# The attention and FFN stage of a fused four-stage kernel, with sums by a ones column, casts on ScalarE and another order of work

**Trace summary.** One profiled execution on the slowest core, in us unless ns is written; L12 is line 12 of the kernel. 1 busy time (PEld: TensorE's weight loads), 2 busy tenths in 40 slices (PEclk: granted clock), 3 DMA queues, 4 the chain that ended last, 5 costly groups with the idle time before them and its releaser, 6 DMA issues.

```text
span 1933.6 us, 47843 instructions
## 1 busy us (share of the span) xinstructions
PE 1622.7 (84%) x15285; PEld 1505.0 (78%) x15286; DVE 1520.4 (79%) x2934; ACT 897.9 (46%) x1652; POOL 873.6 (45%) x794
## 2 busy tenths in 40 slices
PE   2999999999848888898988889888888988676796
PEld 1988898888838888887888888888878887665695
DVE  5888878888758888888888888888888887465574
ACT  1555545455424444444444445444454544343464
POOL 0555555555454454545445454444545442143332
PEclk9999999999969999999999999999999998799997
DMA  7322122221152323223233322333333230122221
GB/s 211 110 82 90 44 90 87 82 92 41 49 137 53 66 65 65 60 53 65 61 65 65 65 60 54 63 63 65 64 61 65 55 65 6 52 73 72 71 74 49
DMA packets 234883, 135.85 MB, mean 70 GB/s; under 512 B 155727, under 2 KB 223081, under 8 KB 234345
## 3 DMA queue, kind: packets, MB, share of 16 engines
q1 hardware_dynamic: 234857, 135.53, 30.1%
HBM read 106.64 MB, written 28.84 MB: 70 GB/s over the span
## 4 chain that ended last, share of the span: by engine, by line
DVE 27%; PE 25%; issue 23%; POOL 14%; SPq 6%; DMA 2%; DVEq 1%; ACT 1%; POOLq 0%; ACTq 0%
POOL stage L1746 8%; PE ps L345 7%; PE ps L346 6%; PE ps L347 6%; DVE hid_h L1286 5%; DVE stage L1453 4%; DVE shared L1443 3%; SPq L416 2%; POOL rstd L1667 2%; PE ps L736 2%; DVE amax L1458 2%; POOL xm L1753 2%; SPq L406 2%; DVE hid_l L1281 2%; DVE shared L1416 1%
## 5 line engine op out<-in xcount | busy, mean ns | idle before, releaser
L1281 DVE TENSOR_TENSOR hid_l<-hid,hid_h 128x512 fp32r<-128x512 f32 x319 | 283.8, 890 | 82.8 <-ACT hid_h L1102 58.5
L1767 POOL TENSOR_TENSOR stage<-stage,amax 128x1024 f32<-128x1024 f32 x64 | 125.3, 1958 | 286.5 <-DVE amax L1458 286.5
L345 PE MATMUL ps<-xh,wc_hi 128*128 128x256 f32 x720 | 216.3, 300 | 38.5 <-DVE xl L1281 21.8
L345 PE MATMUL ps<-wb_hi,hid_h 128*128 128x256 f32 x512 | 168.4, 329 | 60.5 <-DVE hid_l L1281 60.5
L345 PE MATMUL ps<-wc_hi,hid_h 128*128 128x256 f32 (+1 forms) x680 | 201.1, 296 | 20.9 <-DVE hid_l L1281 20.9
L346 PE MATMUL ps<-xl,wc_hi 128*128 128x256 f32 x720 | 206.8, 287 | 0.0
L347 PE MATMUL ps<-xh,wc_lo 128*128 128x256 f32 x720 | 206.7, 287 | 0.0
L1667 POOL TENSOR_TENSOR rstd<-vare,minus_half 128x2 f32<-128x2 f32 x99 | 70.9, 716 | 276.5 <-DVE vare L1303 276.4
L346 PE MATMUL ps<-wc_lo,hid_h 128*128 128x256 f32 (+1 forms) x680 | 195.0, 287 | 0.0
L347 PE MATMUL ps<-wc_hi,hid_l 128*128 128x256 f32 (+1 forms) x680 | 194.9, 287 | 0.0
L345 PEld LDWEIGHTS ps<-xh,wc_hi 128*128 128x128 f32 x720 | 141.0, 196 | 62.2 <-DVE xl L1281 22.5
(11 more groups left out here) (268 smaller groups left out, 5299.2 us busy)
## 6 DMA issues: line engine op xcount, KB each, us to landing
stage<-fside_Bx16xSxS SPq DMA_DIRECT2D x128, 256.0 KB, 5.0
ada<-emb_dram SPq DMA_DIRECT2D x128, 128.0 KB, 2.9
xin<-x SPq DMA_DIRECT2D x144, 64.0 KB, 2.1
l_out<-yout SPq DMA_DIRECT2D x35, 256.0 KB, 2.3
shared<-l_out SPq DMA_DIRECT2D x35, 256.0 KB, 2.7
out<-stage SPq DMA_DIRECT2D x140, 64.0 KB, 1.9
stage<-L_cond_Wi SPq DMA_DIRECT2D x8, 1024.0 KB, 5.0
stage<-L_cond_Wo SPq DMA_DIRECT2D x8, 1024.0 KB, 7.5
```

Source lines behind the costliest of these rows:

```text
L345: pe.matmul(o, lhs[0], rhs[0], start=first, stop=False)
L1281: return dve.tensor_tensor(out_t, whole, high.bitcast(F32), ALU.subtract)
L1767: pool.tensor_tensor(v, v, amax[:, p, :].rearrange("q (h o) -> q h o", o=1).to_broadcast([P, NH, S]), ALU.subtract).then_inc(s["b_sub"], 1)
```

**Starting point.**

| | before |
|---|---|
| time, median of 3 (lowest to highest) | 1938.82 us (1936.69 to 1939.77) |
| profiled execution: time, span | 1935.41 us, 1933.6 us |
| granted TensorE clock, mean share of full speed | 0.945 |
| PE (matmul) busy | 1622.7 us, 84% |
| DVE (VectorE) busy | 1520.4 us, 79% |
| ACT (ScalarE) busy | 897.9 us, 46% |
| POOL (GpSimd) busy | 873.6 us, 45% |
| chain that ended last | DVE 27%, PE 25%, issue 23%, POOL 14% |

**Reference program.**

```python
# 1: a feed-forward expert per sequence (one of 8), residual, layer norm
# 2: attention and FFN
x = _ln(src) * (1.0 + scale) + shift
q = (x @ Wq + bq) ...; k = (x @ Wk + bk) ...; v = (x @ Wv + bv) ...      # 16 heads of 16
scores = einsum('bhqd,bhkd->bhqk', q / sqrt(HEAD_DIM), k) + attention_bias
scores = where(src_mask, -inf, scores)
probs = softmax(scores, axis=-1)
ctx = einsum('bhqk,bhkd->bhqd', probs, v)
x = x + (ctx @ Wo + bo)
h = _ln(x) * g2 + beta2
x = x + (_gelu2(h @ W1 + b1) @ W2 + b2)                                 # D_FF = 1024
# 3: a gated response
pooled = hidden_states.mean(axis=1)
h1 = relu(pooled @ gate_w1.T + gate_b1)
strength = sigmoid(h1 @ gate_w2.T + gate_b2) * sigmoid(safety_score)
response = ((hidden_states @ basis) @ basis.T[:, :R]) @ resp_w.T + resp_b + safety_bias
x = hidden_states + strength * response
# 4: one of three feed-forward branches per sequence, residual, layer norm
```

**Change tried.**

- The sums of the softmax are no longer taken by VectorE. The values have a 17th column of ones for each head, so the product of probabilities and values has the sum beside the context, and VectorE takes the reciprocal of that column. The product is in one PSUM bank per half, and each half is scaled by itself.
- The cast of the FFN's hidden pairs moves from VectorE (`split_hidden`) to ScalarE (`b_act_high`), between the activations; VectorE takes the remainders only.
- The bias of the response enters by two matmuls with a constant matrix `taps` and bias rows in two parts (high and low), in place of an addition on VectorE (`b_correct`); the output is computed from PSUM.
- GpSimd's addition of the second bias to the residual (`b_base2`) waits for the second row normalisation.
- The inverse root of the first norm (`b_root1`) goes ahead of the subtraction of the maxima on GpSimd, and its statistics go to the front of the step on VectorE.
- Queries are computed behind keys, values and the output projection, in two halves in two banks, each with its own semaphore step; scores begin with the first half. The order of the pieces in `b_step` changes on TensorE, VectorE, ScalarE and GpSimd.

```diff
@@ -234,7 +235,9 @@
         prob_t = part(4 * PAIRS * KC * P).rearrange("p (n r q) -> p n r q", r=4, q=P)
         km = part(KC * 2 * TQ).rearrange("p (c h t) -> p c h t", c=KC, h=2)
         qt = part(KC * TQ).rearrange("p (c t) -> p c t", c=KC)
-        vblk = part(PAIRS * 2 * D).rearrange("p (a b d) -> p a b d", a=PAIRS, b=2)
+        vflat = part(PAIRS * 2 * NH * VW)
+        vblk = vflat.rearrange("p (a b g n) -> p a b g n", a=PAIRS, b=2, g=NH // 2)
+        vhead = vflat.rearrange("p (a b g h n) -> p a b g h n", a=PAIRS, b=2, g=NH // 2, h=2)
...
             scores = ps[:, 0:4, :]
-            q_ps, k_ps, v_ps = bank(0, "p (c n) -> p c n", c=KC), bank(1, "p (c n) -> p c n", c=KC), \
-                bank(2, "p (a n) -> p a n", a=PAIRS)
+            k_ps, v_ps = bank(1, "p (c n) -> p c n", c=KC), bank(2, "p (a n) -> p a n", a=PAIRS)
             xT7 = bank(7, "p (c n) -> p c n", c=KC)
-            pv_ps = bank(4, "p (a n) -> p a n", a=PAIRS)
+            pv_ps = [ps[:, 4 + p, 0:NH * VW].rearrange("q (g n) -> q g n", g=NH // 2) for p in range(PAIRS)]
             ctx_ps = bank(5, "p (c n) -> p c n", c=KC)
-            xT4 = bank(4, "p (c n) -> p c n", c=KC)
             wo_ps = bank(3, "p (a n) -> p a n", a=PAIRS)
             y_ps = bank(6, "p (a n) -> p a n", a=PAIRS)
             r_ps = bank(6, "p (a n) -> p a n", a=PAIRS)
             def b_turn_x(i):
                 pe.wait_ge(s["b_xm"], i + 1)
-                turn(xm, xT4).then_inc(s["b_xT"], 1)
-
-            def b_qkv(i):
+                turn(xm, xT).then_inc(s["b_xT"], 1)
+
+            def b_kv(i):
                 pe.wait_ge(s["b_xl"], i + 1)
                 for f in range(KC):
                     last = hidden(k_ps[:, f, :], w["L1_cond_Wk"], xs, f)
                 last.then_inc(s["b_qkv"], 1)
-                for f in range(KC):
-                    last = hidden(q_ps[:, f, :], w["L1_cond_Wq"], xs, f)
-                last.then_inc(s["b_qkv"], 1)
                 for c in range(KC):
                     last = tokens_out(v_ps, [xh, xl], w["L1_cond_Wv"], c, KC)
                 last.then_inc(s["b_qkv"], 1)
+            def b_q(i):
+                for f in range(KC):
+                    hidden(ps[:, 4 * f, 0:TQ], w["L1_cond_Wq"], xs, f).then_inc(s["b_qkv"], 1)
+
             def b_turn_ffn(i):
                 pe.wait_ge(s["b_xn"], i + 1)
                 turn(xn, xT7).then_inc(s["b_xnT"], 1)
-            def b_l2(i, c):
+            def b_l2(i):
                 pe.wait_ge(s["b_x2l"], i + 1)
-                last = tokens_out(r_ps, [hid_h, hid_l], [m_hi, m_lo], c, KC)
-                if c == KC - 1:
-                    last.then_inc(s["b_resp"], 1)
-
-            def b_scores(i, l2=True):
-
-
-                if l2:
-                    b_l2(i - 2, 0)
-                pe.wait_ge(s["b_q"], 2 * i + 2)
+                for p in range(PAIRS):
+                    pe.matmul(r_ps[:, p, :], taps[:, :], resp_rows[:, :], start=(p == 0), stop=False)
+                for c in range(KC):
+                    for p in range(PAIRS):
+                        last = passes(pe, r_ps[:, p, :], [t[:, c, p * P:(p + 1) * P] for t in (hid_h, hid_l)],
+                                      [t[:, c, :] for t in (m_hi, m_lo)], False, c == KC - 1 and p == PAIRS - 1)
+                last.then_inc(s["b_resp"], 1)
+
+            def b_scores(i):
+
                 pe.wait_ge(s["b_v"], i + 1)
-                for p in range(PAIRS):
-                    if p == 1 and l2:
-                        b_l2(i - 2, 1)
-                    for c in range(KC):
+                pe.wait_ge(s["b_x1"], i)
+                for c in range(KC):
+                    pe.wait_ge(s["b_q"], (1 + KC) * i + 2 + c)
+                    for p in range(PAIRS):
                         for b2 in range(2):
                             t0 = p * P + b2 * S
                             for r in range(4):
@@ -750,14 +752,14 @@
                                   [[ht_h[:, c, :], ht_l[:, c, :]] for c in range(KC)], f)
                     if f % 2 == 1:
                         last.then_inc(s["b_fc1"], 1)
-                pe.wait_ge(s["b_corr"], i)
+                pe.wait_ge(s["b_x3"], i)
                 for c in range(FC):
                     if c % 2 == 0:
                         pe.wait_ge(s["b_split"], i * (FC // 2) + c // 2 + 1)
                     last = tokens_out(y_ps, [hid_h, hid_l], w["L1_cond_W2"], c, FC)
                 last.then_inc(s["b_fc2"], 1)
-            def b_values(i):
+            def b_turn_probs(i):
                 pe.wait_ge(s["b_added"], 2 * i + 2)
                 for p in range(PAIRS):
@@ -767,19 +769,19 @@
                             last = pe.transpose(ps[:, p * KC + c, r * P:(r + 1) * P],
                                                 att[:, p, (c * 4 + r) * P:(c * 4 + r + 1) * P], ident)
                     last.then_inc(s["b_pT"], 1)
-                for p in range(PAIRS):
-                    pe.wait_ge(s["b_pTs"], 2 * i + p + 1)
-                    for c in range(KC):
-                        for b2 in range(2):
-                            for r in range(4):
-                                cols_of = slice(c * P + r * 32, c * P + (r + 1) * 32)
-                                last = pe.matmul(pv_ps[b2 * S:(b2 + 1) * S, p, cols_of],
-                                                 prob_t[:, p * KC + c, r, b2 * S:(b2 + 1) * S],
-                                                 vblk[:, p, b2, cols_of], start=True, stop=True)
+
+            def b_values(i, p):
+                pe.wait_ge(s["b_pTs"], 2 * i + p + 1)
+                for c in range(KC):
+                    for b2 in range(2):
+                        for r in range(4):
+                            last = pe.matmul(pv_ps[p][b2 * S:(b2 + 1) * S, c * 4 + r, :],
+                                             prob_t[:, p * KC + c, r, b2 * S:(b2 + 1) * S],
+                                             vblk[:, p, b2, c * 4 + r, :], start=True, stop=True)
                 last.then_inc(s["b_pv"], 1)
             def b_turn_ctx(i):
-                pe.wait_ge(s["b_ctx"], i + 1)
+                pe.wait_ge(s["b_ctx"], 2 * i + 2)
                 turn(ctxn, ctx_ps).then_inc(s["b_ctxT"], 1)
             def b_turn_l2(i):
@@ -810,29 +812,33 @@
             def b_step(i, here=True, prev=True, before=True, after=True):
+                if here:
+                    b_scores(i)
                 if prev:
                     b_turn_ffn(i - 1)
-                if here:
-                    b_scores(i, before)
-                elif before:
-                    for c in range(KC):
-                        b_l2(i - 2, c)
+                if before:
+                    b_l2(i - 2)
                 if prev:
                     b_ffn(i - 1)
                 if here:
-                    b_values(i)
+                    b_turn_probs(i)
+                    b_values(i, 0)
+                if after:
+                    b_turn_x(i + 1)
+                if here:
+                    b_values(i, 1)
                 if prev:
                     b_turn_l2(i - 1)
                 if here:
                     b_turn_ctx(i)
                 if after:
-                    b_turn_x(i + 1)
+                    b_kv(i + 1)
                 if here:
                     b_wo(i)
                 if prev:
                     b_gate1(i - 1)
                 if after:
-                    b_qkv(i + 1)
+                    b_q(i + 1)
                 if prev:
                     b_gate2(i - 1)
...
+            def b_act_k(i):
+                act.wait_ge(s["b_qkv"], (2 + KC) * i + 1)
                 for c in range(KC):
                     for par in range(2):
                         last = act.activation(km[:, c, par, :], ps[:, 1, c * TQ:(c + 1) * TQ], ACT.Identity,
                                               scale=k("head")[:, par:par + 1], bias=bk_head[:, c, par:par + 1])
                 last.then_inc(s["b_q"], 1)
-                act.wait_ge(s["b_qkv"], 3 * i + 2)
+
+            def b_act_q(i):
                 for c in range(KC):
-                    last = act.activation(qt[:, c, :], ps[:, 0, c * TQ:(c + 1) * TQ], ACT.Identity,
-                                          scale=HD ** -0.5, bias=bq[:, c:c + 1])
-                last.then_inc(s["b_q"], 1)
+                    act.wait_ge(s["b_qkv"], (2 + KC) * i + 3 + c)
+                    act.activation(qt[:, c, :], ps[:, 4 * c, 0:TQ], ACT.Identity,
+                                   scale=HD ** -0.5, bias=bq[:, c:c + 1]).then_inc(s["b_q"], 1)
             def b_act_exp(i):
                 for p in range(PAIRS):
@@ -1038,6 +1045,16 @@
                                           ACT.Gelu_apprx_sigmoid, bias=col("L1_cond_b1", f))
                     if f % 2 == 1:
                         last.then_inc(s["b_gelu"], 1)
+                        if f == 1:
+                            act.wait_ge(s["b_resp"], i)
+                        if f >= 3:
```

(152 more changed lines are left out.)

**Effect.** The kernel now needs 0.95% more time.

The changed kernel takes 1956.71 us (median of 4 runs, 1953.82 to 1960.03); the kernel before, in the same comparison, 1938.64 us. The ratio is 1.0095 with a 95% interval of 1.0077 to 1.0113: slower by about 18 us, or 0.95%.

What follows compares the result with a forecast made beforehand. No engine was taken as full; TensorE loses time to waits, the longest 2.0 us. Plus 1.1 and minus 0.1 us gave about 1.0 us a step, over 31 steps 31 us: 1969 us, range 1898 to 1992 us.

Steps and rivals of the forecast that it cites:

- The direction and the interval: Whole kernel: slower, with chance 0.57 (faster 0.36, within 0.2% 0.07); range from 1898 to 1992 us.
- the step's cost: Attention and FFN stage: each repeating step grows by about 1.0 us.
- a step would lose 1.1 us here: First FFN matmul to low half of pair 1: output and first normalisation stand ahead, it ends near 10.4 instead of 9.4.
- a faster second normalisation: Other part of the step: second normalisation, 2.66 us under two GpSimd additions, falls to about 0.75 us, minus 1.9.
- a residual some 2 us later: Other part of the step: output projection comes behind keys and values, so the first residual ends some 2 us later.
- a slower split of the FFN's input: Other part of the step: the two GpSimd additions land on the split of the FFN's input, plus 0.8 us.
- together minus 0.1 us: Other part of the step: written total of the normalisation, residual, split and scores, minus 0.1 us.
- moving the scores would not shorten this chain: Other part of the step: scores move ahead and fill TensorE, with no gain on the chain.
- 31 steps of one cost: Whole kernel: about 1.0 us over 31 steps is 31 us, from 1938.8 to 1969 us.
- work that fits in slack: ScalarE, busy 16.0 us of a step, takes 2.4 us of casts within its slack.
- the wait of 2.0 us: TensorE's longest wait, for the low half of a hidden pair, slowed from 0.69 to 2.27 us beside GpSimd's subtraction.
- the strongest way to the other side: Shorter VectorE queue closes the 2.0 us wait and about 1.6 us of slow matmuls go; step falls 2.6 us, near 1858 us.

**Why the prediction was right, and where its sum was off.**

The direction and the interval were right, and the step's cost nearly (1.0 us forecast, 1.5 us measured at full clock). The time of 1969 us is in part luck: the terms of the sum as named add up to more than it wrote, and it left out that fewer steps would have a slow clock, which took 25 us off.

**The main cause.** The changed kernel is slower because its new order on VectorE puts the first row normalisation directly behind the second row maximum, so that it meets GpSimd's subtraction of the maxima. It takes 2.31 us there instead of 0.73, holds the low halves of the FFN's hidden pairs behind it, and TensorE waits 2.20 us for one. With the normalisation ahead of the maximum instead, all else as changed, the kernel took 1889.1 us against 1956.7, and with it behind the low halves 1893.1 us; the kernel before took 1938.6 us. The first of these keeps the same work ahead of the low half, so it is the collision that costs some 65 us, not the length of the queue. By the trace of that run the low half of pair 1 is ready 1.57 us sooner in a step (8.53 us behind the step's first FFN matmul instead of 10.10); another 0.5 us comes from the low halves of pairs 2 and 3, which no longer meet GpSimd's next operations.

**From the first FFN matmul to the turning of the probabilities.** The prediction said that a step would lose 1.1 us here, all of it at the low half of pair 1, for which TensorE waits. At full clock the stretch went from 14.00 us (896.48 to 910.48 in the trace of before) to 15.08 us (1084.95 to 1100.03): plus 1.08 us. The response's output and the normalisation do stand ahead of that low half, but it ends only 0.6 us later (10.10 us behind the first FFN matmul instead of 9.52; the prediction had 10.4 instead of 9.4). The other 0.5 us comes behind it: the low halves of pairs 2 and 3 take 1.78 and 1.76 us instead of 0.69, beside GpSimd's scaling and shifting of the normalised rows, which now come at that time. The prediction did not have that collision, so its 1.1 us is right in size, and only about half of it arises where it said.

**From there to the next first FFN matmul.** The prediction named a faster second normalisation (minus 1.9 us), a residual some 2 us later and a slower split of the FFN's input (plus 0.8 us), and wrote "together minus 0.1 us". These terms add up to plus 0.9 us. The stretch grew from 18.80 to 19.21 us, plus 0.4 us: the normalisation gave 1.93 us (2.66 to 0.73 us), the residual starts 2.51 us later, the cast takes 0.66 us more (0.43 to 1.09 us), and 0.84 us came back because scores and the response's product are now done before the FFN's input is ready. TensorE began the FFN 0.89 us behind its ready input before the change, and 0.05 us behind it after. The prediction had said that moving the scores would not shorten this chain; that is wrong by this 0.84 us, and it is about what the written sum is short of its own terms. With the terms as named a step would have grown by 2.0 us and the time to about 2001 us, above the stated range. That the new place of GpSimd's addition helps is shown by a run: with the addition waiting for the residual again the kernel took 2018.2 us.

**The clock.** The prediction left the slow-clock stretches as they were. They did not stay: at half clock for part of it, a step takes 1.28 us more before the change and 1.0 to 1.2 us more after it, and the share of such steps fell from 25 of 29 to 7 of 29. That is about 0.85 us a step, some 25 us in 29 steps, and it hides more than half of the loss of 1.5 us. Without it 29 steps would have lost 43 us, not the 18.5 us of the trace. This is the main reason why the time came out 12 us below the predicted 1969 us although the step at full clock lost 1.5 and not 1.0 us.

**Outside the 29 steps.** The prediction had no term for the first and last tiles. In the profiled executions the time up to the first FFN matmul of the second tile grew by 11.0 us, and what follows the steady part fell by 4.9 us, together plus 6 us. The forecast took 31 steps of one cost for all of it. The cause was not looked for by a run.

**Where the expected gain went.** The prediction put the casts on ScalarE down as work that fits in slack, and kept the wait of 2.0 us, since GpSimd's subtraction stays. For this kernel the wait did stay (2.20 us), but the subtraction alone does not make it. With the casts on ScalarE alone and everything else as before, the kernel took 1853.2 us against 1941.4, a gain of 88 us: without a cast in front, the low half gets in ahead of the subtraction (0.67 instead of 2.27 us), TensorE's longest wait for a low half falls from 2.0 to 0.6 us, and all 29 steps run at full clock. The prediction had this mechanism only as the strongest way to the other side (the wait and the slow stretch both go), with 1858 us for the whole change. The new order took that gain back by placing another long operation where the cast had stood.

The Trainium skill describes the collision on the page "SBUF — State Buffer", section "Who interferes with whom": VectorE and GpSimd share a pair of ports; casts and `tensor_scalar` in a two-port mode, and a `tensor_tensor` with two inputs in SBUF against a GpSimd operation that reads SBUF, contend with it for them, and "issue order, not op shape, decides who blocks". By that rule reductions and additions out of PSUM go on beside GpSimd. The traces agree: the addition of the bias out of PSUM took 1.21 us beside a subtraction and a softmax sum (a reduction of the same shape as the maximum) 1.21 us beside a multiplication on GpSimd, both as elsewhere, the low half 2.27 instead of 0.69 us, and with the normalisation ahead of the maximum it was GpSimd's subtraction that took 3.49 instead of 2.00 us.

**What stays open.** Both repaired orders of the changed kernel (1889.1 and 1893.1 us) are still 36 to 40 us above the kernel with the casts alone, though they have less work on VectorE. By the traces, with the normalisation behind the low halves the part from the first FFN matmul to the turning of the probabilities takes 13.22 us against 12.35 us, and the rest of a step 19.21 us against 18.73. In those two stretches stand the response's output, now ahead of the additions, and the output projection, now behind keys and values. Moving the output behind the second maximum gave 7.5 us (1949.2 us), but the second FFN product then waited 1.8 us for it and more steps had the slow clock; the place of the output projection was not tried by itself. The sums by a ones column and the bias by two matmuls were not tried alone either. Nor do the runs show what decides how many operations of VectorE get through: with the normalisation ahead of the maximum three low halves in a row did while GpSimd was held, and with it behind them only the first did, the second taking 2.39 us.

**What to carry to other kernels.**

Before moving work off a busy engine, find the instruction that it has in hand when GpSimd begins a long operation. In these traces the one that VectorE had begun got through, and mostly the next one of the colliding kinds (a normalisation, or a remainder of two operands in SBUF) waited until GpSimd was done; in one order three in a row got through and GpSimd waited. Put there what another engine waits for, or fill the time with reductions and operations out of PSUM. Change the order by one neighbour at a time and time each: one exchange was worth 68 us here, while the whole change took 108 us of VectorE's busy time away and made the kernel 18 us slower.

**What the runs showed of the hardware that was not expected.**

The slow-clock stretches of TensorE go with waits of about 2 us, but not one for one. In the kernel before, all 29 steps had the same 2.0 us wait, and 25 had a slow stretch and 4 had none (34.08 and 32.80 us). In the three kernels whose longest wait for a low half was 0.6 us (the two with the normalisation moved, and the one with the casts alone), all 29 steps of the steady part ran at 1.00, though each still had a wait of 1.0 or 1.3 us elsewhere in the step. (Each count is of one profiled execution.) With two waits of mostly 2.2 and 2.4 us in a step (GpSimd's addition early again), all steps had a clock of 0.91 to 0.96. A change that only shifts a wait can thus change the share of slow steps: with the response's output moved behind the second maximum, TensorE's longest wait was 1.8 us instead of 2.2, the step at full clock fell by 0.69 us, but slow steps rose from 7 to 20 of 29, and of about 20 us (29 steps of 0.69) 13 us were left in the 29 steps and 7.5 us in the time of the kernel.
